# First attention: ScalarE writes minus the maxima into the even score banks, and the maxima are taken further ahead

## The diff under test

The `mrow` products are left out for the even tiles, except the first. In their place TensorE makes the product of ones and `mrow` once for each chunk ("minus", in two banks of the ring), ScalarE copies it to SBUF (`minus_all`), and then copies it into both banks of the even score buffer ahead of each even tile (`seed`); the products of that tile accumulate onto it with start=False. On ScalarE the copy for tile T + 2 stands between the exponentials of T and T + 1. The maxima are taken two couples further ahead (EARLY1 6 to 8), their last reduction and the transpose come one step earlier, and the "minus" item takes the transpose's old place in step 5.

```diff
--- before.py
+++ after.py
@@ -54,7 +54,7 @@
 
 
 COUPLES = [(q, kc) for kc in range(NC) for q in range(QT)]
-EARLY1 = 6
+EARLY1 = 8
 
 
 def last_item1(k, j):
@@ -67,8 +67,10 @@
     if j in (3, 6) and k // NC + 1 < PAIRS:
         half = 0 if j == 3 else 1
         return ("K", k // NC + 1, 2 * c + half) if c < 2 else ("V", k // NC + 1, 2 * (c - 2) + half)
+    if j == 4 and k + 1 < CHUNKS1:
+        return ("fin", k + 1)
     if j == 5 and k + 1 < CHUNKS1:
-        return ("fin", k + 1)
+        return ("minus", k + 1)
     if j == (7 if k < LAST1 else 4) and k > 0:
         return ("y", k - 1)
     return None
@@ -103,6 +105,11 @@
     return tiles[2 * n:2 * n + 2]
 
 
+def seeded1(T):
+
+    return T % 2 == 0 and T > 0
+
+
 def couple1(k, j, half):
 
     n = 2 * j + half
@@ -118,7 +125,7 @@
     early = [("couple", 1, *c) for c in COUPLES[:EARLY1]]
     return ([("T", c) for c in range(NC)] + [("Q", 0), ("K", 0, 0), ("V", 0, 0), ("V", 0, 1), ("K", 0, 1)] + tiles[0]
             + [("K", 0, 2)] + tiles[1] + [("K", 0, 3), ("V", 0, 2), ("V", 0, 3)] + tiles[2] + [("Q", 1)] + tiles[3]
-            + [("rows",)] + early[:3] + [("fin", 0)] + early[3:])
+            + [("rows",)] + early[:3] + [("fin", 0)] + early[3:] + [("minus", 0)])
 
 
 def uses1():
@@ -127,6 +134,8 @@
     def use(it):
         if it[0] == "couple":
             uses.extend([("max", *it[1:], h) for h in range(2)])
+        elif it[0] == "minus":
+            uses.extend([(*it, h) for h in range(2)])
         else:
             uses.append(it)
     for it in start1():
@@ -257,6 +266,7 @@
         q_all = sb("q_all", [128, 2 * NC, CW], F32R)
         qhi, qlo = q_all[:, 0:NC, :], q_all[:, NC:2 * NC, :]
         mrow = sb("mrow", [128, 2, CW], F32R)
+        minus_all = sb("minus_all", [128, 2, CW])
         onesw = sb("onesw", [128, 128], F32R)
         ones64 = sb("ones64", [128, 64])
         v1 = sb("v1", [128, 2, NT, 128])
@@ -334,6 +344,7 @@
         dve_own = sem("dve_own")
         sc_ready = [sem(f"sc_ready{u}") for u in range(2)]
         exp_done, pv_done, o_copied = sem("exp_done"), sem("pv_done"), sem("o_copied")
+        seeded = sem("seeded")
         pool_acc, dve_acc = sem("pool_acc"), sem("dve_acc")
         rec_ready, onorm_ready, row_ready = sem("rec_ready"), sem("onorm_ready"), sem("row_ready")
         mx_ready, m_dma = sem("mx_ready"), sem("m_dma")
@@ -455,20 +466,35 @@
                 k, t = T // NT, T % NT
                 p, c, u = k // NC, k % NC, T % 2
                 of_keys = slice(t * 128, (t + 1) * 128)
-                if T >= 2:
+                if seeded1(T):
+                    pe.wait_ge(seeded, T // 2)
+                elif T >= 2:
                     pe.wait_ge(exp_done, T - 1)
                 if t == 0:
                     wait_free(pe, ("Q", k))
                     pe.wait_ge(kl_ready, NC * (p + 1))
                 for n, (of_k, of_q) in enumerate(((khi, qhi), (khi, qlo), (klo, qhi))):
                     for h in range(2):
-                        nc.tensor.matmul(sc[u][:, h, :], of_k[half(h), p % 2, of_keys], of_q[half(h), c, :],
-                                         start=(n == 0), stop=False)
-                if t == 0:
+                        last = nc.tensor.matmul(sc[u][:, h, :], of_k[half(h), p % 2, of_keys], of_q[half(h), c, :],
+                                                start=(n == 0 and not seeded1(T)), stop=(n == 2 and seeded1(T)),
+                                                skip_group_check=seeded1(T))
+                        if n == 2 and seeded1(T):
+                            last.then_inc(sc_ready[u], 1)
+                if seeded1(T):
+                    return
+                if t < 2:
                     pe.wait_ge(m_dma, 32 * (k + 1))
                 for h in range(2):
                     nc.tensor.matmul(sc[u][:, h, :], onesw[half(h), :], mrow[half(h), k % 2, :],
                                      start=False, stop=True).then_inc(sc_ready[u], 1)
+
+            def minus(k):
+
+                pe.wait_ge(m_dma, 32 * (k + 1))
+                for h in range(2):
+                    bank = begin(("minus", k, h))
+                    end(nc.tensor.matmul(bank[:], onesw[half(h), :], mrow[half(h), k % 2, :], start=True, stop=True),
+                        ("minus", k, h))
 
             def values(T):
                 k, t = T // NT, T % NT
@@ -520,6 +546,8 @@
                     fin(it[1])
                 elif kind == "sums":
                     sums(it[1])
+                elif kind == "minus":
+                    minus(it[1])
                 else:
                     y(it[1])
 
@@ -709,10 +737,11 @@
                     pe.wait_ge(pair0_dma, 16 * 2)
                 elif it == ("rows",):
                     pe.wait_ge(pairs_dma, 16 * 3)
+                elif it == ("minus", 0):
+                    pe.wait_ge(blank, 4)
+                    scores(0)
+                    scores(1)
                 item1(it)
-            pe.wait_ge(blank, 4)
-            scores(0)
-            scores(1)
             for k in range(CHUNKS1):
                 for j in range(STEPS1):
                     for n in range(2):
@@ -787,6 +816,22 @@
                         act.wait_ge(dve_acc, dve_adds(old))
                 nc.scalar.activation(prob[:, T % SLOTS1, :, :], sc[T % 2][:, :, :], ACT.Exp, scale=SCALE1).then_inc(exp_done, 1)
 
+            def seed(T):
+
+                if T % NT < 4:
+                    for h in range(2):
+                        wait_free(act, ("minus", T // NT, h))
+                act.wait_ge(exp_done, T - 1)
+                nc.scalar.activation(sc[T % 2][:, :, :], minus_all[:], ACT.Copy).then_inc(seeded, 1)
+
+            def minus_copy(k):
+                for h in range(2):
+                    wait_full(act, ("minus", k, h))
+                    if k > 0:
+                        act.wait_ge(seeded, NT * k // 2 - 1)
+                    nc.scalar.activation(minus_all[:, h, :], ring[bank_of(("minus", k, h))][:],
+                                         ACT.Copy).then_inc(free[bank_of(("minus", k, h))], 1)
+
             def copy_o1(k):
                 act.wait_ge(pv_done, STEPS1 * (k + 1))
                 if k > 0:
@@ -872,12 +917,16 @@
                     v_copy(*it[1:])
             exps(0)
             exps(1)
+            minus_copy(0)
+            seed(2)
             for k in range(CHUNKS1):
                 for j in range(STEPS1):
                     for n in range(2):
                         T = NT * k + 2 * (j + 1) + n
                         if T < NT * CHUNKS1:
                             exps(T)
+                        if n == 0 and T + 2 < NT * CHUNKS1:
+                            seed(T + 2)
                     if (k, j) == (CHUNKS1 - 2, 0):
                         act.wait_ge(ld2, 16 * LOADS2)
                         act.wait_ge(ld3, 16 * LOADS3)
@@ -888,6 +937,8 @@
                         v_copy(*it[1:])
                     elif it and it[0] == "sums":
                         sums_copy(it[1])
+                    elif it and it[0] == "minus":
+                        minus_copy(it[1])
                     for it in LATE1.get((k, j), []):
                         item2(it)
                 copy_o1(k)
@@ -1567,7 +1618,7 @@
 
             for k in range(CHUNKS1):
                 for j in range(STEPS1):
-                    if j == STEPS1 - 3 and k + 1 < CHUNKS1:
+                    if j == STEPS1 - 4 and k + 1 < CHUNKS1:
                         mred(k + 1)
                     for n in range(2):
                         cp = couple1(k, j, n)
```

## The computation

```python
qkv = x @ W_qkv + b_qkv
q, k, v = (qkv[:, :, 0], qkv[:, :, 1], qkv[:, :, 2])      # [b, s, H, D], H = 16, D = 64
k = k + pos_enc[None, :, None, :]
scale = jnp.sqrt(jnp.asarray(D, dtype=x.dtype))
scores = jnp.einsum('bqhd,bkhd->bhqk', q, k) / scale
attn = jax.nn.softmax(scores, axis=-1)
out = jnp.einsum('bhqk,bkhd->bqhd', attn, v)
out = out.reshape(b, s, H * D)
return out @ W_out + b_out
```

## Baseline

| | before |
|---|---|
| median of 3 executions | 2346.36 us (2345.83 to 2356.46) |
| the profiled execution, its span | 2347.39 us, 2345.5 us |
| PE busy | 2214.1 us (94%) |
| DVE busy | 1769.9 us (75%) |
| ACT busy | 1192.2 us (51%) |
| POOL busy | 1236.6 us (53%) |
| mean granted TensorE clock | 0.975 |
| PE, `mrow` products (L470) | 207.0 us in 1024 instructions |
| ACT, exps of the first attention (L788) | 525.1 us in 512 instructions |

### Profiler output for the unedited kernel

The page is one execution under the profiler, slowest core; times in us unless marked ns, Lnnn a source line. Parts: engine busy times, 40 slices in busy tenths (PEclk is TensorE's granted clock), DMA queues, the critical chain, the costliest instruction groups (busy, mean ns, idle before and its releaser), DMA issues.

```text
span 2345.5 us, 35843 instructions
## 1 busy us (share of the span) xinstructions
PE 2214.1 (94%) x13030; PEld 1065.4 (45%) x13030; DVE 1769.9 (75%) x2826; ACT 1192.2 (51%) x1525; POOL 1236.6 (53%) x763
## 2 busy tenths in 40 slices
PE   5999999999999999999999999898899999999997
PEld 2545545555555555555555544332333333333334
DVE  5677777777777877777777766788898898888813
ACT  0334444444444444444444444277777777777773
POOL 1586776786786786876876777322032024006003
PEclk8899999999999999999999999599999999999998
DMA  3000000000000000000000000000000000000000
GB/s 114 1 1 1 1 1 1 1 1 1 1 1 1 1 1 1 1 1 1 1 1 1 1 19 1 1 1 1 2 1 1 1 1 6 1 2 6 1 1 10
DMA packets 12265, 11.30 MB, mean 5 GB/s; under 512 B 2112, under 2 KB 10944, under 8 KB 11968
## 3 DMA queue, kind: packets, MB, share of 16 engines
q1 hardware_dynamic: 12096, 9.01, 1.3%
HBM read 7.69 MB, written 1.05 MB: 4 GB/s over the span
## 4 chain that ended last, share of the span: by engine, by line
PE 70%; DVE 12%; issue 9%; POOL 5%; ACT 3%; DMA 0%; SPq 0%; DVEq 0%; POOLq 0%; ACTq 0%
PE acc_o L482 14%; PE acc_o L611 10%; PE scores L465 10%; PE scores L578 9%; DVE accp L1311 5%; PE ring L445 5%; POOL accp L940 3%; DVE mxp L1277 3%; PE ring L567 3%; PE scores L470 3%; ACT prob L806 3%; PE ring L664 2%; PE ring L656 2%; PE ring L409 1%; PE ring L414 1%
## 5 line engine op out<-in xcount | busy, mean ns | idle before, releaser
L788 ACT ACTIVATE prob<-scores 128x1024 f32<-128x1024 f32 x512 | 525.1, 1026 | 614.8 <-PE scores L470 579.8
L940 POOL TENSOR_TENSOR accp<-accp,prob 128x1024 f32<-128x1024 f32 x318 | 781.8, 2459 | 93.6 <-ACT prob L788 62.7
L1277 DVE TENSOR_REDUCE mxp<-ring 128x1 f32<-128x512 f32 x1024 | 636.8, 680 | 208.7 <-PE ring L445 208.5
L1383 DVE TENSOR_REDUCE mxp<-ring 128x1 f32<-128x512 f32 x788 | 509.0, 683 | 74.0 <-PE ring L567 70.2
L482 PE MATMUL acc_o<-prob,v 128*64 128x512 f32 x2048 | 498.6, 608 | 0.0
L465 PE MATMUL scores<-q_all,k_all 64*128 64x512 f32 x3072 | 473.9, 409 | 0.0
L806 ACT ACTIVATE prob<-scores 128x512 f32<-128x512 f32 x512 | 306.7, 599 | 205.3 <-PE scores L578 205.2
L465 PEld LDWEIGHTS scores<-q_all,k_all 64*128 64x128 f32 x3072 | 274.4, 185 | 181.1 <-issue 129.3
L445 PE MATMUL ring<-k_all,q_all 64*128 64x512 f32 x1024 | 283.6, 429 | 33.9 <-DVE mxp L1277 29.4
L567 PE MATMUL ring<-k_all,q_all 32*128 32x512 f32 x788 | 305.7, 484 | 7.5 <-DVE mxp L1383 3.8
L578 PE MATMUL scores<-q_all,k_all 32*128 32x512 f32 x1024 | 258.9, 501 | 44.4 <-ACT prob L806 43.8
(11 more groups left out here) (189 smaller groups left out, 1719.3 us busy)
## 6 DMA issues: line engine op xcount, KB each, us to landing
w_all<-w_pairs SPq DMA_DIRECT2D x1, 1344.0 KB, 10.6
pos_sb<-pos SPq DMA_DIRECT2D x1, 1024.0 KB, 5.7
w_sb<-w SPq DMA_DIRECT2D x4, 256.0 KB, 4.8
mrow<-m_rows SPq DMA_DIRECT2D x64, 2.0 KB
w_all<-w SPq DMA_DIRECT2D x1, 1024.0 KB, 5.5
q_all<-m_rows SPq DMA_DIRECT2D x64, 2.0 KB
out<-ff SPq DMA_DIRECT2D x4, 256.0 KB, 2.2
wout_sb<-wout_pairs SPq DMA_DIRECT2D x1, 512.0 KB, 7.1
```

The costliest lines, as they stand in the source:

```text
L788: nc.scalar.activation(prob[:, T % SLOTS1, :, :], sc[T % 2][:, :, :], ACT.Exp, scale=SCALE1).then_inc(exp_done, 1)
L940: nc.gpsimd.tensor_tensor(accp[:, k % 2], accp[:, k % 2], prob[:, T % SLOTS1], ALU.add).then_inc(pool_acc, 1)
L1277: done(nc.vector.reduce_max(mxp1[k % 2][:, h * QT + q, kc:kc + 1], bank[:], AX.X), ("max", k, q, kc, h))
L1383: done(nc.vector.reduce_max(mxp2[n % 2][:, h * QT + q, kc:kc + 1], bank[:], AX.X), key)
```

## On the chip

The kernel needs nearly the same time, 0.28% less.

The changed kernel took 2344.18 us in the median of 20 executions, the kernel before beside it 2347.41 us in as many: a ratio of 0.9972, with a 95% interval from 0.9961 to 0.9983. The forecast was 2317 us. (One execution of the changed kernel took 7836.88 us at a granted clock of 0.241 and is left out of the ratio, and the kernel before has two groups of times, 2345 to 2348 and 2352 to 2358 us, with its profile in the lower one.)

A forecast was written before the change was run, and what follows sets the result against it. TensorE was taken to bound steps 1 to 5, VectorE steps 7 and 0; 1.15 us saved less about 0.2 us for the transpose, net 0.95 us over 31 chunks, about 29 us, gave 2317 us, range 2298 to 2340.

The forecast's parts named there:

- 0.95 us in each of 31 chunks: First attention: net gain per chunk after 1.15 us saved and about 0.2 us for the moved transpose; about 29 us in all.
- The bias pair costs TensorE 0.23 us: Even score tiles, one a step: the bias products dropped there take 0.23 us in the chain of waits.
- Steps 7 and 0 give nothing: There VectorE, with two added prob tiles besides the maxima, goes on setting the pace, so dropped bias products save no time.
- "Five steps count", 1.15 us: Steps 1 to 5 of a chunk: TensorE runs without a gap, so each saves 0.23 us, 1.15 us together.
- The transpose costs 0.2 us in its new place: Transpose of the maxima, moved from the end of step 5 to the end of step 4, adds about 0.2 us.
- The new pair and its copy are hidden behind step 5's reciprocal: The products for minus the maxima, about 0.45 us, lie in a hidden stretch and add nothing to a chunk.
- ScalarE has room for the copies; the transfers come in time: Each step: exp and copy take about 2.2 us, leaving about 1 us; maxima transfers have some 4.3 us after the transpose.
- No price at the start: Before the steady chunks: the forecast's sum held no term for a later start.
- 31 equal chunks: Whole first attention: the same net 0.95 us was counted for every one of 31 chunks, about 29 us.
- transfers or copies that hold TensorE by 1 to 1.5 us a chunk: Step 5's new pair: late transfers or ScalarE copies take the whole gain, about 2358 us; slower by over 0.5% had 0.08.

## Afterwards

### Why the prediction was wrong

The forecast was 2317 us, 29 us less than before, from 0.95 us in each of 31 chunks. Measured were 3 us. The main cause of the small result is VectorE: through its four adds of `prob` tiles in steps 7 and 0 of each chunk it, and not TensorE, ends last there and on into step 1, so that much of the time taken from TensorE turned into waiting for a ring bank. With these adds cut to 8 columns of each head, the same change lowered the time by 27.4 us (2297.3 to 2270.0 us) and a chunk by 1.12 us; with the full adds a chunk fell by 0.60 us (43.04 to 42.44). This does not part the adds' own time from what they lose beside GpSimd's adds: alone they take 1.22 us, and the last of a chunk took 2.17 to 2.77 us. On top of that came single losses of about 10 us, at the start and where VectorE's and GpSimd's adds met.

By the traces, 23 steady chunks gave 14.0 us where the forecast counts 21.9; the start and the first two distances cost 10.2 us where it counts a gain of 1.9; the other six distances gave 0.5 us where it counts 5.7; the end cost 1.8 us. So the forecast missed more outside the steady chunks than in them.

- **The bias pair costs TensorE 0.23 us.** Right.
- **Steps 7 and 0 give nothing.** Right in the two chunks of four with keys in step 6, wrong in the other two: there VectorE's last add took 2.54 us in place of 2.77, beside a GpSimd add that started 7.40 in place of 7.64 us after VectorE's first add, and from VectorE's first add to step 1's value products 13.42 us became 13.20. That is why these chunks fell by 0.73 us and the others by 0.46. With the adds small, eight steps of 0.23 us less 0.43 us for the new pair would be 1.41 us; 1.12 us were measured. The changed kernel still waited in step 3, and step 1 gave 0.09 us: by the traces VectorE's last add of a chunk, though cut to 128x16, still took 2.10 us beside GpSimd's add in both kernels.
- **"Five steps count", 1.15 us, since TensorE runs without a gap in steps 1 to 5.** This step failed: three counted. Between the start of step 1 and `onorm` a chunk with keys in step 6 went from 25.93 us (687.40 to 713.33) to 25.47 us (689.25 to 714.72). Steps 2, 4 and 5 gave their 0.23 us. Step 1 gave nothing: VectorE comes out of its last add late, and the couple there (two products of rounded scores, whose maxima VectorE takes) takes 0.54 us where bias pair and couple took 0.23 and 0.30. Step 3 gave nothing either: VectorE's two passes over the new queries (0.75 us each) stand there ahead of the step's reductions, so that the bank for the step's last product is free at VectorE's time; its couple takes 0.69 us in the chain where it took 0.45. With reductions over 128 of 512 columns in both kernels step 3 did give most of its share (5.42 to 5.25 us between value products, 5.65 us in both with full reductions), so it is VectorE's work there that holds it. Busy shares hide this: VectorE was 75% busy on average and TensorE 94%, which does not tell who ends last in a given step.
- **The transpose costs 0.2 us in its new place.** Right: with the maxima moved ahead alone, the chunks that met no collision grew from 42.98 to 43.17 us.
- **The new pair and its copy are hidden behind step 5's reciprocal.** Right (0.43 us in the chain, and from `onorm` to VectorE's add 6.25 us before and 6.26 after). The forecast missed what they do besides. The transpose's departure alone makes step 6 shorter, lets the sum `kf` end 0.09 us before GpSimd's add instead of 0.12 us after it, and so puts GpSimd's key split ahead of VectorE's add: that cost 1.8 us in two chunks of four and made the kernel with the maxima ahead alone 1.1% slower than before. In the changed kernel the new pair stands in the transpose's old place and pushes `kf` back (its end 678.28 us, VectorE's add at 678.35 with 1.23 us), so that VectorE is first again, but by little: GpSimd's add had ended 0.03 us ahead of `kf`. That this is the new pair's doing is read from the traces; no run took it alone away.
- **ScalarE has room for the copies; the transfers come in time.** Right. The copy takes 1.03 us, ends 1.5 us before the next even scores, and without the copies a chunk took the same 42.4 us.
- **No price at the start.** Missed, +5.1 us. 2.7 us are the wait for the first copy, as the kernel without copies shows (its first add at 115.08 us against 117.82); the rest is put down to two early couples and the new pair, at a granted clock of 0.58 from 70 to 80 us (0.67 before), which no run showed by itself.
- **31 equal chunks.** Missed. The second distance grew by 4.35 us. GpSimd's add started 0.05 us ahead of VectorE's, which then took 3.40 us in place of 1.21, TensorE waited 3.10 us, and its value products took 3.68 us instead of 1.94 at a granted clock of 0.70. In the last four distances the kernel gained nothing; two of VectorE's adds there took 3.24 and 3.25 us where the same ones took 2.62 before. Such meetings are not the same from kernel to kernel: the kernel without copies has two places where two such adds in a row take 3.37 to 3.42 us, at 380 and 896 us, in distances of 47.6 and 47.0 us, where the changed kernel, past its second distance, has none.

The way in which the forecast let the time come out higher, transfers or copies that hold TensorE by 1 to 1.5 us a chunk, did not happen. The danger lay in two engines that the change does not touch. What remains open is the last 1.8 us, behind the first attention, and which meetings make the kernel before fall into its two groups of times.

On this behaviour the Trainium skill, in "SBUF — State Buffer", section "Who interferes with whom", says that a VectorE instruction with two inputs in SBUF contends with a GpSimd instruction that reads SBUF, and that the order of issue decides who blocks. These traces agree: at 165.17 us VectorE's add started 0.04 us after a GpSimd add of 2.35 us and took 3.40 us, close to the sum of the 2.31 us that GpSimd still ran and its own 1.2 us; in the kernel before, at 676.50 us, it started 0.09 us ahead and took 1.22 us, and GpSimd's split of 1.04 us took 2.03. With VectorE's adds cut to 128x16, the one that started 0.30 us behind GpSimd's took 2.10 us in place of 0.17.

### What to carry to other kernels

Before a saving on the busiest engine is counted once a step, go through the chain of one period step by step and ask in each which engine would end last if the saving were there; here three of eight steps remained, and one more in half of the chunks. Where VectorE and GpSimd both add tiles in SBUF, look at which of two near starts comes first: a shift of 0.2 us elsewhere can swap them and cost 1.8 us each time, and one wait that fixed the order brought 1.4 us of that back. Try the parts of a change one by one: moving the maxima ahead was a loss of 26 us by itself, which the whole change does not show.

### What the runs showed of the hardware that was not expected

- Two adds of 1.2 and 2.4 us alone: the one of VectorE takes 3.39 or 3.40 us when it starts 0.04 or 0.05 us behind GpSimd's, 1.2 us when it starts ahead.
- An add of VectorE of 128x16 alone takes 0.17 us; 0.30 us behind the start of a GpSimd add of 128x1024 it took 2.10 us.
- After waits of TensorE that ended at 164.71 (1.61 us) and 174.34 us (3.10 us) the granted clock fell, from 1.00 over 160 to 170 us to a mean of 0.70 over 170 to 180 us, with value products of 3.68 us against 1.94 at full clock.
- ScalarE writes 128x1024 f32 from SBUF into two PSUM banks in 1.03 us, as long as an exp from and to the same sizes.
